# The values product of the output attention pass, the hyperedge softmax over the nodes and the last hyperedge sum, each cut into smaller pieces

**Profile.** One profiled execution on the slowest core, in us unless ns is written; L12 is line 12 of the kernel. 1 busy time (PEld: TensorE's weight loads), 2 busy tenths in 40 slices (PEclk: granted clock), 3 DMA queues, 4 the chain that ended last, 5 costly groups with the idle time before them and its releaser, 6 DMA issues. The chain is left out here.

```text
span 478.5 us, 8019 instructions; the slowest of 8 cores (473.4 to 478.5 us)
## 1 busy us (share of the span) xinstructions
PE 399.6 (84%) x3190; PEld 198.9 (42%) x3190; DVE 376.0 (79%) x513; ACT 280.1 (59%) x433; POOL 90.3 (19%) x55
## 2 busy tenths in 40 slices
PE   4999979866989999898989898977678868877761
PEld 1444544623444545454545354733454422223211
DVE  0005987499998999999999999059565879999974
ACT  1000020447878787787777777526733687899932
POOL 1000000100000010000101010100003368999930
PEclk9999999999999999999999998997999989999996
DMA  7996800120000000000000000000005000000000
GB/s 195 290 149 155 281 6 1 56 121 1 3 0 2 1 1 1 2 2 1 1 1 1 0 4 0 3 0 0 3 0 178 0 1 0 1 0 2 0 0 22
DMA packets 13620, 17.78 MB, mean 37 GB/s; under 512 B 8960, under 2 KB 10240, under 8 KB 13456
## 3 DMA queue, kind: packets, MB, share of 16 engines
q1 hardware_dynamic: 13584, 17.28, 13.2%
HBM read 17.02 MB, written 0.26 MB: 36 GB/s over the span
## 5 line engine op out<-in xcount | busy, mean ns | idle before, releaser
L648 ACT ACTIVATE l_probs<-l_probs,l_neg_max 128x1024 f32<-128x1024 f32 x72 | 83.0, 1153 | 43.9 <-DVE l_neg_max L735 43.9
L723 DVE TENSOR_TENSOR l_scaled_scores<-wide,adj_rows 128x1024 f32<-128x1024 f32 x72 | 87.9, 1221 | 5.2 <-PE wide L472 4.4
L735 DVE CUSTOM_DVE_ANT_0 l_probs<-l_scaled_scores,l_probs 128x1024 f32<-128x1024 f32 x72 | 87.6, 1217 | 0.1
L658 ACT ACTIVATE l_probs_t<-pair 128x512 f32<-128x512 f32 x144 | 77.3, 589 | 9.9 <-PE pair L484 9.5
L472 PE MATMUL wide<-l_keys,l_xt 64*128 64x512 f32 x256 | 70.0, 623 | 0.2 <-DVE l_scaled_scores L723 0.2
L484 PEld LDWEIGHTS pair<-ident,l_probs 64*128 64x128 f32 x1152 | 44.3, 141 | 58.6 <-issue 49.4
L484 PE MATMUL pair<-ident,l_probs 64*128 64x64 f32 x1152 | 51.6, 230 | 18.7 <-ACT l_probs_t L658 13.1
L498 PE MATMUL spare<-l_probs_t,xn 128*64 128x256 f32 x480 | 65.9, 396 | 0.0
L730 DVE TENSOR_SCALAR l_probs<-l_scaled_scores 128x1024 f32<-128x1024 f32 x72 | 54.8, 761 | 2.0 <-PE pair L484 1.9
L498 PEld LDWEIGHTS spare<-l_probs_t,xn 128*64 128x64 f32 x480 | 29.4, 137 | 42.7 <-issue 28.5
L1204 DVE SCALAR_TENSOR_TENSOR adj_rows<-wide,l_agg_f,l_beta 128x1024 f32<-128x1024 f32 x32 | 40.9, 1281 | 4.1 <-PE wide L990 3.9
(11 more groups left out here) (281 smaller groups left out, 544.3 us busy)
## 6 DMA issues: line engine op xcount, KB each, us to landing
adjT<-in_adjT SPq DMA_DIRECT2D x8, 512.0 KB, 9.8
adj_rows<-in_adj SPq DMA_DIRECT2D x8, 512.0 KB, 11.2
adjT_early<-in_adjT SPq DMA_DIRECT2D x1, 2048.0 KB, 7.9
l_adjT_late<-in_adjT SPq DMA_DIRECT2D x1, 2048.0 KB, 8.2
l_w_raw<-in_weight SPq DMA_DIRECT2D x2, 768.0 KB, 18.0
l_whT<-in_WhT SPq DMA_DIRECT2D x2, 256.0 KB, 20.1
l_wh<-in_Wh SPq DMA_DIRECT2D x2, 256.0 KB, 6.4
l_maskT<-in_HT SPq DMA_DIRECT2D x2, 256.0 KB, 4.2
```

Of the source, the lines that this page charges most:

```text
L648: nc.scalar.activation(a.probs[q % 3][:, :], a.probs[q % 3][:, :], ACT.Exp, bias=a.neg_max[:, col:col + 1], scale=-1.0, accum_out=a.sums[: ...
L658: nc.scalar.activation(a.probs_t[n % 2][:, :, turned_columns(c, t)], half_of(k.pair, t).rearrange("p (m n) -> p m n", n=F), ACT.Copy).then ...
L723: nc.vector.tensor_tensor(by_parity(a.scaled_scores[q % 2][:, :]), by_parity(k.wide[q % 2][:, :]), adj_by_parity(q % NC), ALU.mult).then_i ...
L735: nc.vector.tensor_tensor_reduce(out=a.probs[q % 3][:, :], in0=a.scaled_scores[q % 2][:, :], in1=a.probs[q % 3][:, :], scale=-1.0, scalar= ...
```

**Starting point.**

| | us |
|---|---|
| median of 3 runs (lowest to highest) | 482.11 (481.11 to 482.62) |
| the profiled execution, its own time | 480.55 |
| span of its slowest core (all cores 473.4 to 478.5) | 478.5 |
| busy in the span: TensorE matmul, VectorE, ScalarE, GpSimd | 399.6, 376.0, 280.1, 90.3 |
| output pass in the trace, from its first product of scores to its last sum | about 321 to 352.6 |
| hypergraph layer, from its first transposes to the mix | 358.4 to 470.1 |

**Computes.**

```python
def _L2_gnn_ref(flow_x, graph, Wh, bh, W_out, b_out):
    def gat_layer(x, graph, W, b):
        h = x @ W
        s = jnp.einsum('bnd,bmd->bnm', h, h) * graph
        s = jnp.where(s == 0.0, NEG_INF, s)
        a = jax.nn.softmax(s, axis=2)
        return jnp.einsum('bnm,bmd->bnd', a, h) + b
    ...                                              # 8 heads, concatenated: x
    out = gat_layer(x, graph, W_out, b_out)          # the output pass
    return jax.nn.leaky_relu(out, negative_slope=0.01)

def _L3_gnn_ref(x, H, adj, nhid, W, W_ind, a_node, a_gn, a_ge, fcW, fcb, av):
    h = x @ W                                        # 1024 nodes, 64 features
    s = jax.nn.leaky_relu(h @ a_node, 0.2)
    logits = jnp.where(H.T[None, :, :] > 0, s[:, None, :], NEG)
    alpha = jax.nn.softmax(logits, axis=-1)          # 64 hyperedges, over the nodes
    agg = jnp.einsum('ben,bnf->bef', alpha, h)
    beta = jax.nn.sigmoid((h @ a_gn)[:, None, :] + (agg @ a_ge)[:, :, None])
    all_he = beta[..., None] * h[:, None, :, :] + (1.0 - beta[..., None]) * agg[:, :, None, :]
    industry = jnp.einsum('nm,bmf->bnf', adj / deg, x @ W_ind)
    all_he = jax.nn.elu(all_he)
    he = jax.nn.elu(agg)
    def attn_scores(f): return jnp.tanh(f @ fcW + fcb) @ av
    logits2 = jnp.where(H[None, :, :] > 0, attn_scores(he)[:, None, :], NEG)
    coefs1 = jax.nn.softmax(logits2, axis=-1)
    g = jnp.einsum('bne,benf->bnf', coefs1, all_he)
    pair = jnp.stack([industry, g], axis=2)
    return jnp.einsum('bnk,bnkf->bnf', jax.nn.softmax(attn_scores(pair), axis=-1), pair)

x = _layernorm(x + _L2_gnn_ref(...)); x = _layernorm(x + _L3_gnn_ref(...))   # the last two of four layers
```

**Patch.** In the output pass the first half's product with the values takes two quarters in step 4 and two in step 5; the first part of the second half follows in steps 6 and 7, and its second part after step 7. In the hypergraph layer, partitions 64 to 127 take nodes of their own (the other half), so the logits, the mask, the leaky step, the maximum and the exponential work on 512 columns; the two halves' maxima and sums are brought together by two small products and seven small VectorE steps and one small exponential, and their weights are applied to the aggregate. The products for the message sums move from this chain to later places, three of the eight into the first turn of the loop; five matmuls that only kept TensorE busy are gone. One copy of the coefficients moves from ScalarE to VectorE. The last row's product, its sum, g and the product with fcW go by halves of 512 columns.

```diff
-def weigh_last_values(j):
+def weigh_last_values(j, blocks=range(NC)):
 
 pe.wait_ge(turned_read, 8 * LAST + 4 * j + 4)
-for block in range(NC):
+for block in blocks:
     for t in range(2):
         last = nc.tensor.matmul(ctx_bank(LAST)[tile_of(t), (2 + j) * P:(3 + j) * P], values(block), a.probs_t[LAST % 2][:, block, (2 * t + j) * P:(2 * t + j + 1) * P],
                                 start=block == 0, stop=block == NC - 1)
-if j == 1:
+if j == 1 and block == NC - 1:
...
+pieces = ((0, 1), (2, 3), (), ())[c] if out and live else (c,) if live else ()
...
 if live and c == 3:
-    weigh_values(n, c)
+    for piece in pieces:
+        weigh_values(n, piece)
...
 if live and c < 3:
-    weigh_values(n, c)
+    for piece in pieces:
+        weigh_values(n, piece)
...
-if out and step in (ST - 1, ST):
-    weigh_last_values(step - ST + 1)
+if out and step in (ST - 2, ST - 1):
+    weigh_last_values(0, range(G) if step == ST - 2 else range(G, NC))
+if out and step == ST:
+    weigh_last_values(1)
...
 last.then_inc(turned, 1)
 pe.wait_ge(xt_act, 1)
 pe.wait_ge(xt_dve, 1)
-from_features(spare, 1).then_inc(logits, 1)
+for t in range(2):
+    last = nc.tensor.matmul(spare[tile_of(t), 0:H2], w.w_raw[tile_of(t), 1, 0:E], xt[tile_of(t), :], start=True, stop=True)
+last.then_inc(logits, 1)
 from_features(k.wide[0], 0).then_inc(h_in_psum, 1)
-message_chunks(range(0, 1))
 pe.wait_ge(alpha_step, 1)
 from_features(spare, 2).then_inc(gates, 1)
-message_chunks(range(1, 2))
-keep_busy(nc, k, 5, k.wide[1])
-
-pe.wait_ge(hT_ready, 1)
-pe.wait_ge(h_split, 1)
+
+pe.wait_ge(alpha_shifted, 1)
+nc.tensor.matmul(k.wide[1][:, H2:H2 + P], neg_max[:, :].broadcast_to([P, P]), k.ident[:, :], start=True, stop=True).then_inc(max_in_psum, 1)
 pe.wait_ge(alpha_exp, 1)
+for j in range(G):
+    last = nc.tensor.transpose(k.wide[1][:, j * P:(j + 1) * P], alpha[:, j * P:(j + 1) * P], k.ident[:, :])
+last.then_inc(alpha_in_psum, 1)
+pe.wait_ge(max_step, 2)
+nc.tensor.matmul(k.wide[1][:, H2:H2 + P], alpha_sum[:, :].broadcast_to([P, P]), k.ident[:, :], start=True, stop=True).then_inc(sum_in_psum, 1)
+pe.wait_ge(alphaT_act, 1)
 for c in range(NC):
-    last = nc.tensor.transpose(k.wide[0][:, c * P:(c + 1) * P], alpha[:, place(c):place(c) + P], k.ident[:, :])
-last.then_inc(alpha_in_psum, 1)
-pe.wait_ge(rinv_ready, 1)
-nc.tensor.matmul(k.wide[1][:, H2:H2 + P], alpha_rinv[:, :].broadcast_to([P, P]), k.ident[:, :], start=True, stop=True).then_inc(rinv_in_psum, 1)
-pe.wait_ge(alphaT_act, 1)
-pe.wait_ge(alphaT_dve, 1)
-for c in range(NC):
-    last = nc.tensor.matmul(k.wide[1][tile_of(c % 2), 0:P], k.xn[:, c, 0, :], alphaT[:, c, :], start=c < 2, stop=c >= NC - 2)
+    last = nc.tensor.matmul(k.wide[1][tile_of(c % 2), 0:E], k.xn[:, c, 0, :], alphaT[:, c // 2, tile_of(c % 2)], start=c < 2, stop=c >= NC - 2)
 last.then_inc(alpha_x_in_psum, 1)
-message_chunks(range(2, 3))
-pe.wait_ge(alpha_x_ready, 1)
-pe.wait_ge(rinv_read, 1)
-nc.tensor.matmul(k.wide[1][:, H2 + P:H2 + P + 1], alpha_x[:, :], w.wa[:, 2:3], start=True, stop=True).then_inc(age_in_psum, 1)
-nc.tensor.matmul(pair[0:F, AGGT], w.w_raw[:, 0, 0:F], alpha_x[:, 0:E], start=True, stop=True)
+x_per_edge = alpha_x[:, :, :].rearrange("p t e -> p (t e)")
+pe.wait_ge(alpha_x_ready, 2)
+nc.tensor.matmul(k.wide[1][:, H2 + P:H2 + P + 1], x_per_edge, w.wa[:, 2:3], start=True, stop=True).then_inc(age_in_psum, 1)
+nc.tensor.matmul(pair[0:F, AGGT], w.w_raw[:, 0, 0:F], alpha_x[:, 0, :], start=True, stop=True)
 for j in range(2):
...
     if i == 0:
         pe.wait_ge(pick_ready, 1)
+        pe.wait_ge(h_split, 1)
         pe.wait_ge(half_age_ready, 1)
...
     if i == 0:
         pe.wait_ge(coef_step, 1)
-        nc.tensor.matmul(shared_bank[:, 0:F], alpha_x[:, :], w.w_raw[:, 0, 0:F], start=True, stop=True).then_inc(agg_in_psum, 1)
+        nc.tensor.matmul(shared_bank[:, 0:F], x_per_edge, w.w_raw[:, 0, 0:F], start=True, stop=True).then_inc(agg_in_psum, 1)
+        message_chunks(range(5, 8)).then_inc(messages_in_psum, 1)
...
 spread(0)
+message_chunks(range(0, 1))
+pe.wait_ge(hT_ready, 1)
 pe.wait_ge(he_ready, 1)
 nc.tensor.matmul(k.wide[0][:, 0:E], w.fcw[0:F, :], he[:, :], start=True, stop=True).then_inc(edge_in_psum, 1)
 pe.wait_ge(agg_cols, 2)
 pe.wait_ge(tanh_e_ready, 1)
 nc.tensor.matmul(pair[:, SCORES], w.cols[:, 1:2].broadcast_to([P, P]), tanh_e[:, :], start=True, stop=True).then_inc(scores_in_psum, 1)
 spread(1)
+message_chunks(range(1, 3))
+spread(2)
 message_chunks(range(3, 4))
-spread(2)
-message_chunks(range(4, 6))
 spread(3)
...
+message_chunks(range(4, 5))
 pe.wait_ge(coef_ready, 1)
 pe.wait_ge(beta_tanh_ready, 2)
 for c in range(NC):
     for t in range(2):
         last = nc.tensor.matmul(c_of_nodes[tile_of(t), place(c):place(c) + P], coef[:, c, :], k.ident[:, :], start=True, stop=True)
 last.then_inc(c_in_psum, 1)
-message_chunks(range(7, 8)).then_inc(messages_in_psum, 1)
...
-add_up(LAST)
-
-pe.wait_ge(g_ready, 1)
 for t in range(2):
-    last = nc.tensor.matmul(half(k.wide[0], t), w.fcw[tile_of(t), :], g[tile_of(t), :], start=True, stop=True)
-last.then_inc(g_fc_in_psum, 1)
+    pe.wait_ge(p_done, LAST + 1 + t)
+    nc.tensor.matmul(pair[tile_of(t), 0:H2], ones_at[:, 0:F], half(p_t[LAST % 2], t), start=False, stop=True).then_inc(summed, 1)
+for t in range(2):
+    pe.wait_ge(g_ready, t + 1)
+    nc.tensor.matmul(half(k.wide[0], t), w.fcw[tile_of(t), :], g[tile_of(t), :], start=True, stop=True).then_inc(g_fc_in_psum, 1)
...
+act.wait_ge(alpha_shifted, 1)
+nc.scalar.activation(alpha[:, 0:H2], masked[:, 0:H2], ACT.Exp, bias=neg_max[:, :], scale=-1.0, accum_out=alpha_sum[:, :]).then_inc(alpha_exp, 1)
+act.wait_ge(max_step, 2)
+nc.scalar.activation(weight_of[:, :, :], to_max[:, :, :], ACT.Exp).then_inc(weight_step, 1)
+act.wait_ge(alpha_in_psum, 1)
+nc.scalar.activation(alphaT[:, 0:G, :].rearrange("p c e -> p (c e)"), half(k.wide[1], 0), ACT.Copy).then_inc(alphaT_act, 1)
+act.wait_ge(h_split, 1)
 nc.scalar.activation(hT[:, :], k.wide[0][:, :], ACT.Copy).then_inc(hT_ready, 1)
-act.wait_ge(alpha_shifted, 1)
-nc.scalar.activation(alpha[:, :], masked[:, :], ACT.Exp, bias=neg_max[:, :], scale=-1.0, accum_out=alpha_sum[:, :]).then_inc(alpha_exp, 1)
-act.wait_ge(alpha_in_psum, 1)
-nc.scalar.activation(alphaT[:, 0:G, :].rearrange("p c e -> p (c e)"), half(k.wide[0], 0), ACT.Copy).then_inc(alphaT_act, 1)
-act.wait_ge(rinv_in_psum, 1)
-nc.scalar.activation(rinv_cols[:, :], k.wide[1][:, H2:H2 + P], ACT.Copy).then_inc(rinv_read, 1)
...
-act.wait_ge(c_in_psum, 1)
-nc.scalar.activation(c_and_cbeta[0:F, :], c_of_nodes[0:F, :], ACT.Copy).then_inc(c_copied, 1)
...
+    act.wait_ge(g_fc_in_psum, h + 1)
     nc.scalar.activation(half(g_tanh, h), half(k.wide[0], h), ACT.Tanh, bias=w.cols[:, 0:1]).then_inc(g_tanh_ready, 1)
...
-nc.vector.tensor_tensor(masked[:, :], spare[:, :], w.maskT[:, :], ALU.mult).then_inc(alpha_step, 1)
+nc.vector.tensor_tensor(masked[:, 0:H2], spare[:, 0:H2], w.maskT[:, :], ALU.mult).then_inc(alpha_step, 1)
 dve.wait_ge(alpha_step, 1)
-nc.vector.scalar_tensor_tensor(out=leaky[:, :], in0=masked[:, :], scalar=0.2, in1=masked[:, :], op0=ALU.mult, op1=ALU.max).then_inc(alpha_step, 1)
+nc.vector.scalar_tensor_tensor(out=leaky[:, 0:H2], in0=masked[:, 0:H2], scalar=0.2, in1=masked[:, 0:H2], op0=ALU.mult, op1=ALU.max).then_inc(alpha_step, 1)
 dve.wait_ge(alpha_step, 2)
-nc.vector.tensor_tensor_reduce(out=masked[:, :], in0=leaky[:, :], in1=w.fillT[:, :], scale=-1.0, scalar=3.0e38,
+nc.vector.tensor_tensor_reduce(out=masked[:, 0:H2], in0=leaky[:, 0:H2], in1=w.fillT[:, :], scale=-1.0, scalar=3.0e38,
                                op0=ALU.add, op1=ALU.min, accum_out=neg_max[:, :]).then_inc(alpha_shifted, 1)
 dve.wait_ge(h_hi, 1)
-dve.wait_ge(hT_ready, 1)
 nc.vector.tensor_tensor(h_s[E:P, :], k.wide[0][E:P, :], f32(h_s[E:P, :]), ALU.subtract).then_inc(h_split, 1)
-dve.wait_ge(alpha_exp, 1)
-nc.vector.reciprocal(alpha_rinv[:, :], alpha_sum[:, :]).then_inc(rinv_ready, 1)
-dve.wait_ge(alpha_in_psum, 1)
-nc.vector.tensor_copy(alphaT[:, G:NC, :].rearrange("p c e -> p (c e)"), half(k.wide[0], 1)).then_inc(alphaT_dve, 1)
+
+of_halves = k.wide[1][:, H2:H2 + P].rearrange("p (t e) -> p t e", e=E)
+for_both = lambda t: t[:, :].unsqueeze(1).broadcast_to([P, 2, E])
+dve.wait_ge(max_in_psum, 1)
+nc.vector.tensor_copy(half_sums[:, :, :], of_halves).then_inc(max_step, 1)
+dve.wait_ge(max_step, 1)
+nc.vector.tensor_tensor(all_max[:, :], half_sums[:, 0, :], half_sums[:, 1, :], ALU.min).then_inc(weight_step, 1)
+dve.wait_ge(weight_step, 1)
+nc.vector.tensor_tensor(to_max[:, :, :], for_both(all_max), half_sums[:, :, :], ALU.subtract).then_inc(max_step, 1)
+dve.wait_ge(weight_step, 2)
+dve.wait_ge(sum_in_psum, 1)
+nc.vector.tensor_tensor(half_sums[:, :, :], of_halves, weight_of[:, :, :], ALU.mult).then_inc(weight_step, 1)
+dve.wait_ge(weight_step, 3)
+nc.vector.tensor_tensor(all_sum[:, :], half_sums[:, 0, :], half_sums[:, 1, :], ALU.add).then_inc(weight_step, 1)
+dve.wait_ge(weight_step, 4)
```

(58 more changed lines are left out.)

**Estimate beforehand.** The prediction took the changed places to lie on serial chains, so that shortening them shortens the end. Terms 1.5 + 2.2 - 1.0 + 0.8 + 0.9 = 4.4 us off 482.1 gave 477.7 us, range 474.5 to 480.6.

**Effect.** Faster: a run takes 0.74% less time than it did.

The changed kernel took 478.42 us (median of 20 runs, 475.12 to 482.53) against 481.56 us for the kernel before (median of 20); the ratio of the two is 0.9926, with a 95% interval of 0.9910 to 0.9943: faster by 0.7%. The ratio is formed from runs in the chip's faster state alone, so it need not equal that of the two medians (0.9935). The profiled execution's slowest core has a span of 474.8 us (478.5 before), the mean of the eight spans is 473.3 (476.3 before).

A forecast was written before the change was run, and what follows sets the result against it.

The forecast's parts named there:

- The output pass: Output pass: with earlier pieces the last values product can start near 346.2 instead of 347.83; about 1.5 us off.
- The softmax chain: Head of the hypergraph layer: three VectorE passes and the exponential lose about half their columns; net 2.2 us off.
- The clock: Softmax chain: TensorE has less to do and may fall to half clock; 1 us lost on average.
- The loop: Loop's first turn: three message products delay some work, but the idle and slow stretch shrinks; gain of 0.8 us.
- The tail: Tail: the first tanh half can begin about a microsecond earlier, and the mix follows 0.9 us earlier.
- The way to the other side: Half clock from softmax through gate and edge scores (6 us), loop held up 2 us: 485.5 us; chance slower 0.07.

**Why the prediction was right on the time and where its terms were off.**

The forecast was 477.7 us, 4.4 us less than 482.1; the changed kernel took 478.42 us, and the measured ratio of 0.9926 is 3.6 us less. The cause of the gain, in means of the eight cores of one profiled execution of each kernel: 1.74 us in the output pass, 1.47 us in the softmax chain up to the first gate (VectorE's first pass of the loop), 1.82 us in the loop and 0.07 us in the tail. Of this 2.39 us are lost again between the first gate and the loop's first product with the coefficients, because TensorE's clock falls there on seven of eight cores. That makes 2.7 us in the traces.

**The output pass, forecast 1.5 us, measured 1.74: right, in its mechanism too.** The last values product waited behind the other part of its half, from 345.90, when its data were there, to 347.83. In the changed kernel it starts 0.19 us behind its data. The pass alone, put into the kernel before, gave a ratio of 0.9957 (0.9928 to 0.9987) and the same 1.74 us in the trace.

**The softmax chain, forecast 2.2 us, measured 1.47: this term was too large.** It counted 2.3 us for half the columns. From one slowest core to the other (core 3 before, core 1 after) the passes gave 1.7: the mask, the leaky step and the pass for the maximum went from 4.36 to 3.07 us together, the exponential from 1.15 to 0.72. The pass for the maximum took 1.40 us at 512 columns on core 1 (1.22 at 1024 columns before), since GpSimd's copy for the spreads was still running until 358.95 and the pass ended at 359.49; where that copy ended in time (core 6) it took 0.69. The leaky step was stretched in the same way by an earlier one of these four copies, to between 0.88 and 1.15 us on all eight cores. The merging of the halves came out on the path: the aggregate's product waited 1.24 us for VectorE's weighted sums on core 1, behind seven small passes of 0.22 to 0.55 us in a row that bring together the halves' maxima and sums. And 0.25 of the missing 0.7 us was lost ahead of the mask (2.81 us in the mean, 2.56 before), where four cores were at the low clock (3.2 to 3.4 us from the first transposes to the mask, 2.35 on the others).

**The clock, forecast a loss of 1 us on average, measured 2.39: the term that was furthest off.** The forecast named the half clock, but gave it a price for longer products only. Two things came on top. A message product ahead of the product for the edge scores takes 1.98 us at 1.2 GHz (1.08 us at 2.4), so VectorE waited 1.89 us for the scores on core 1 (+1.50 us in the mean). And so delayed, the subtraction of the node maximum met GpSimd's first sum and took 2.09 us for 0.69 (+1.33 us in the mean). Core 6, with its clock at 1.00 there, had neither and took 109.1 us for the layer where the others took 111.7 to 112.4. Filler matmuls, whose result nobody reads, were put into TensorE's gaps in the softmax chain of the changed kernel. With the order of its other work unchanged, the clock was at 1.00 from the aggregate on and the scores were on time on all eight cores, with 11.5 us from the first gate to the loop's first product (14.3 in the mean of the changed kernel). Moving the message product away without the filler put the scores on time and lost the same time at the next spreads (14.1 us for that stretch). So the low clock is the cause, and the order of the products only decides at which wait it shows. The Trainium skill, "TensorE: Matmul & The Clock Gate", section "What's actually happening", says that the throttled clock is the default and that activity releases it; the traces agree: 1.00 with the filler, 0.50 without it on the same stretch.

**The loop, forecast a gain of 0.8 us, measured 1.82: right in its mechanism, too small.** Before, TensorE was idle for 3.74 us in the loop's second turn, the clock fell to 0.50 behind it, and VectorE waited 2.03 us for a spread (core 3). Three message products now stand ahead of that place, TensorE's idle there is 1.40 us, its clock stays at 1.00 on all eight cores, VectorE's wait is 0.45 us (core 1), and the interval from VectorE's second to its third product with the coefficients shrinks from 4.43 us (more on some cores) to 2.86. Filler in that idle of the kernel before kept the clock at 1.00 on seven cores and took 1.2 us off the loop there, though it held up one product by 1.06 us. The other 0.6 us were not tested by themselves.

**The tail, forecast 0.9 us, measured 0.07: this term failed.** Only the first tanh came 0.24 us earlier, counted from the start of VectorE's last product with the coefficients, where the forecast had about a microsecond. VectorE's half of that product took 0.68 us in place of 1.21, but TensorE was still at the row before: it started the first half's sum 1.04 us after VectorE's product began, against 1.27 us for the whole before. The two halves of g share no engine time: each is a VectorE pass of 0.68 us on 64 partitions, 1.40 us for both, where one pass of 0.69 us on 128 partitions did the whole before. So the second half of the product with fcW and the transposes behind it start later than before, counted the same way (transposes 4.68 us after the last product's start, 4.20 before), and what the first half gains is used up.

The clock cost 1.4 us more than forecast, the tail fell 0.8 us short and the chain 0.7 us; the loop (1.0 us) and the output pass (0.2 us) gave more. That is why the gain is smaller than forecast, and that the total came so near is in part luck, since these misses offset each other. Whether the time fell by more than the 2.7 us of the traces is left open: the interval of the ratio begins at 2.7 us, and one profiled execution of each kernel cannot tell more. The way to the other side that the forecast held strongest, half clock through the gate and edge scores (6 us) and then a loop held up by 2 us, happened in part: on four cores the clock was low from the aggregate's products to past the edge scores, on three for a shorter stretch around the first gate. It cost 2.39 us in the mean and not 6, and the loop was not held up but gained.

**What to carry to other kernels.**

When a serial chain is shortened by taking work off TensorE, look for where its clock falls next: the price is not only longer products but every wait that was just met, here a score that came 1.89 us late and a pass that then ran into GpSimd. Put useful products where TensorE's idle lets its clock fall (the loop, with three message products ahead of its idle, gained 1.8 us), and keep them out from between a short product and its reader. Cutting a pass by partitions halved nothing on VectorE: the sum g took 0.69 us on 128 partitions and 0.68 us for each half on 64.

**What the runs showed of the hardware.**

- The clock does not fall at the same place on all cores of one execution: with the same program, seven cores of the changed kernel had a granted clock of 0.50 between the aggregate's products and the edge scores (about 10 us on four of them, a shorter stretch on three), and one had 1.00. Cores 2, 3, 4 and 6 had been at the low clock at the mask (3.2 to 3.4 us from the first transposes to the mask, 2.35 on the others).
- Filler has a price, and a higher one where the clock is already low: the same 23 products made the stretch from exponential to aggregate 5.55 us on the five cores with a high clock, 6.75 on one and 7.7 on two that had been at the low clock (5.0 without filler).
- A VectorE pass that reads two tensors from SBUF was held until GpSimd's instruction had ended: on core 1 the subtraction of 0.69 us ended 0.54 us after GpSimd's sum (374.75 and 374.21), and the pass for the maximum 0.54 us after GpSimd's copy (359.49 and 358.95). A reduction that reads one tensor, just ahead of that subtraction and beside the same sum, took its usual 0.69 us. The Trainium skill, "SBUF — State Buffer", section "SBUF: two separate sides", tells of a port pair that one of the two holds for a whole instruction while the other blocks; these two ends agree with it.
